# Score products of window attention: lower and upper 64 output partitions in turn instead of one half after the other

### What does this kernel compute?

```python
# attention; xw: (windows, N=64 tokens, DIM=96), 256 windows per sample
qkv = (xw @ qkv_w.T + qkv_b).reshape(-1, N, 3, HEADS, HD).transpose(2, 0, 3, 1, 4)
q, k, v = (qkv[0], qkv[1], qkv[2])
attn = jnp.einsum('bhqd,bhkd->bhqk', q * SCALE, k)
attn = attn + bias[None]                        # and the mask of the shifted windows
attn = jax.nn.softmax(attn, axis=-1)
out = jnp.einsum('bhqk,bhkd->bhqd', attn, v).transpose(0, 2, 1, 3).reshape(-1, N, DIM)
out = out @ proj_w.T + proj_b
...
x = x + attention(_gn(x))
x = x + dynamic_depthwise_conv_7x7(_gn(x))
```

### Which lines change?

The two loops around the score products change places. Before, the three products of the first window (output partitions 0 to 63) were issued, then the three of the second (64 to 127). After, the products alternate between the two windows. The same six products are made, from the same operands into the same places, behind the same wait and ahead of the same signal.

```diff
             def scores(pr, n, ua, i):
                 pe.wait_ge(s_qk, 2 * (ua + 1))
-                for w in range(2):
-                    wi = 2 * (pr % UP) + w
-                    for j in range(PAIRS):
+                for j in range(PAIRS):
+                    for w in range(2):
+                        wi = 2 * (pr % UP) + w
                         last = mm(ps_s[pr % 2][N * w:N * (w + 1), P * j:P * (j + 1)],
                                   q[i][:, j, N * wi:N * (wi + 1)], kk[i][:, wi, :, :].rearrange("c a n -> c (a n)"),
                                   start=True, stop=True)
```

### What did one profiled run look like?

One profiled execution on the slowest core, in us unless ns is written; L12 is line 12 of the kernel. 1 busy time (PEld: TensorE's weight loads), 2 busy tenths in 40 slices (PEclk: granted clock), 3 DMA queues, 4 the chain that ended last, 5 costly groups with the idle time before them and its releaser, 6 DMA issues.

```text
span 3745.0 us, 59266 instructions
## 1 busy us (share of the span) xinstructions
PE 3419.8 (91%) x21848; PEld 2759.1 (74%) x21848; DVE 1452.9 (39%) x3400; ACT 1183.0 (32%) x2134; POOL 875.7 (23%) x1041
## 2 busy tenths in 40 slices
PE   4999939999999999399999998599999999993999
PEld 2777739996666666299977776599966666663999
DVE  4777750004444444600037777400144444443000
ACT  2666600004444444100036665000044444440000
POOL 2555510003332332100035554000033223230000
PEclk9999969997555555599999999799965555556999
DMA  8100222224000002211250003112320000001221
GB/s 141 37 0 0 45 54 59 60 60 73 0 0 0 0 0 45 45 59 59 59 83 0 0 0 72 43 59 59 77 39 0 0 0 0 0 5 35 60 59 56
DMA packets 134174, 135.17 MB, mean 36 GB/s; under 512 B 14958, under 2 KB 118094, under 8 KB 131534
## 3 DMA queue, kind: packets, MB, share of 16 engines
q1 hardware_dynamic: 83406, 108.87, 13.4%
q10 hardware_dynamic: 50688, 25.17, 2.3%
HBM read 105.50 MB, written 30.94 MB: 36 GB/s over the span
## 4 chain that ended last, share of the span: by engine, by line
PE 88%; SPq 4%; DMA 4%; DVE 2%; issue 0%; ACT 0%; ACTq 0%; DVEq 0%
PE bank L921 33%; PE bank L814 19%; PE bank L824 8%; PE bank L845 7%; PE bank L835 6%; PE bank L805 5%; PE bank L796 5%; PE bank L799 5%; DMA x<-in_x 3%; SPq L265 3%; DVE grp L706 1%; DMA band<-diag 1%; SPq L204 1%; SPq L275 0%; SPq L247 0%
## 5 line engine op out<-in xcount | busy, mean ns | idle before, releaser
L921 PE MATMUL bank<-x,band 128*128 128x128 f32 (+1 forms) x5376 | 1227.7, 392 | 171.4 <-DMA band<-diag 171.4
L921 PEld LDWEIGHTS bank<-x,band 128*128 128x128 f32 x5376 | 1226.8, 323 | 173.0 <-issue 172.7
L321 POOL TENSOR_TENSOR s<-s,mx 128x384 f32<-128x384 f32 x512 | 435.7, 851 | 2446.0 <-DVE mx L581 2446.0
L814 PEld LDWEIGHTS bank<-kk,q 96*64 96x64 f32 x6144 | 633.7, 176 | 344.1 <-issue 318.9
L814 PE MATMUL bank<-kk,q 96*64 96x128 f32 x6144 | 793.4, 350 | 19.0 <-DVE s L576 9.4
L576 DVE TENSOR_TENSOR s<-bank,bias 128x384 f32<-128x384 f32 x512 | 285.2, 557 | 718.2 <-PE bank L814 716.5
L746 DVE TENSOR_TENSOR sq<-bank,crow 128x512 f32<-128x512 f32 x96 | 66.4, 691 | 1217.8 <-PE bank L921 1217.8
L327 POOL TENSOR_TENSOR s<-s,rc 128x384 f32<-128x384 f32 x512 | 423.5, 827 | 7.6 <-DVE rc L589 7.6
L393 ACT ACTIVATE s<-s 128x384 f32<-128x384 f32 x512 | 267.0, 522 | 448.0 <-POOL s L321 448.0
L397 ACT ACTIVATE pt<-bank 128x384 f32<-128x384 f32 x512 | 247.7, 484 | 451.0 <-PE bank L824 450.8
L377 ACT ACTIVATE q<-bank,qkb,qkm 96x512 f32<-96x512 f32 x384 | 279.7, 763 | 320.5 <-PE bank L796 320.5
(11 more groups left out here) (106 smaller groups left out, 1532.1 us busy)
## 6 DMA issues: line engine op xcount, KB each, us to landing
band<-diag SPq DMA_DIRECT2D x192, 133.0 KB, 2.6
x<-in_x SPq DMA_DIRECT2D x8, 3072.0 KB, 30.1
out<-sq ACTq DMA_DIRECT2D x96, 256.0 KB, 3.4
band<-diag SPq DMA_DIRECT2D x192, 122.5 KB, 2.8
xc<-in_x SPq DMA_DIRECT2D x12, 1536.0 KB, 18.7
xc<-in_x SPq DMA_DIRECT2D x4, 1344.0 KB, 20.0
diag<-band SPq DMA_DIRECT2D x2, 1596.0 KB, 21.6
diag<-taps SPq DMA_DIRECT2D x4, 563.5 KB
```

The source lines that it names most:

```text
L321: nc.gpsimd.tensor_tensor(s[pr % 4][:], s[pr % 4][:], mx[pr % 4][:].unsqueeze(2).broadcast_to([P, HEADS, N]), ALU.subtract).then_inc(s_sub, 1)
L814: last = mm(ps_s[pr % 2][N * w:N * (w + 1), P * j:P * (j + 1)], q[i][:, j, N * wi:N * (wi + 1)], kk[i][:, wi, :, :].rearrange("c a n -> c ...
L921: last = mm(ps_conv[gi][:, W * cc:W * (cc + 1)], band[i][:, :, K * cc + dx], img, start=(dx == 0), stop=(dx == K - 1))
```

### How fast was the old version?

| what | value |
|---|---|
| median of three runs | 3747.1 us |
| the three runs | 3745.88, 3747.1, 3999.4 us |
| span of the profiled execution | 3745.0 us |
| TensorE matmul busy | 3419.8 us (91% of the span) |
| VectorE, ScalarE, GpSimd busy | 39%, 32%, 23% |
| score products (L814), busy | 793.4 us in 6144 records |
| 200 to 300 us (attention, sample 0): granted clock, score records | 1.00, 372 |
| 1200 to 1300 us (attention, sample 1): granted clock, score records | 0.50, 216 |
| 2100 to 2200 us (attention, sample 2): granted clock, score records | 1.00, 372 |
| 3000 to 3100 us (attention, sample 3): granted clock, score records | 0.50, 227 |
| 200 to 300 us: busy us of TensorE, VectorE, ScalarE, GpSimd | 100.00, 71.45, 68.40, 50.89 |
| 1200 to 1300 us: busy us of TensorE, VectorE, ScalarE, GpSimd | 100.00, 43.55, 42.30, 30.39 |

### Faster or slower?

The edit cost 7.4% of the run time.

The changed kernel took 4025.4 us (median of four, 4023.5 to 4027.1) against 3747.3 us: the ratio is 1.074, with a 95% interval of 1.073 to 1.076. It is slower by 278 us, although at either clock level a pair's score products take less time than before. The kernel before, and one experiment, have now and then an execution about 220 to 250 us longer than the others, and the comparisons leave these out.

A forecast was written before the change was run, and what follows sets the result against it. The prediction took attention as bound by TensorE; score savings of 52 us at full and 110 us at half clock, 162 us together, gave about 3585 us if the clock kept its pattern. It predicted 3590 us, range 3520 to 3830 us.

The forecast's parts named there:

- TensorE sets the pace of attention, so shorter scores shorten the run: Attention: TensorE has no idle time mid-stage, VectorE is busy 71 us in 100 at full clock, so score savings shorten the run.
- Five changes of output partitions in a pair's scores instead of one: Score products of a pair: four more partition changes, each about 0.05 us (full clock) or 0.11 (half), save 0.2 and 0.43 us.
- The sum of 162 us, if the clock keeps its pattern: Attention scores: 256 pairs at each clock save 52 + 110 = 162 us, giving about 3585 us with the clock pattern unchanged.
- Sample 2's stall grows to about 3 us, and it may drop to half clock: Sample 2's image-load wait: TensorE arrives 2 us earlier, the stall grows from 1.03 to about 3 us; half clock possible.
- Sample 0 was left out: Sample 0's attention: the prediction gave no stall or clock drop there; its slow case had only sample 2 dropping.
- The slow outcome: Sample 2's attention drops to half clock: about 3820 us, or 3850 with smaller score gain; slower by over 2%: chance 0.18.
- A price of about 1.85 us per pair for the lost clock: Sample 2's attention at half clock: its 128 pairs cost about 1.85 us more each, 235 us together.

The follow-up runs named there:

- run 103: Not a run label but a time, "made the run 103 us shorter": alternating against old order, VectorE's image-load wait moved later in both, 3123.4 against 3226.0 us.

### Why was the prediction wrong?

The prediction of 3590 us failed at sample 0, which it took for safe, and the cause of the outcome, 4025.4 us, is TensorE's clock. TensorE, made faster, arrives earlier at a wait for the image load near the start of each sample's attention, stands idle for about 4 us in two samples where it had stood idle for 1 us or not at all, and the granted clock drops to 0.50 in that idle time and stays there for the rest of the attention stage. With VectorE's wait for the load moved four pairs later, the same alternating kernel took 3123.4 us instead of 4025.4 and kept the full clock; with the old order and VectorE's work lengthened so that TensorE stalled 3.11 and 2.63 us in those two samples, both fell to half clock without any alternation, and the kernel took 4261.7 us.

The four combinations of order and clock were measured:

| order of the scores | full clock in all four samples | half clock in all four |
|---|---|---|
| lower half first | 3226.0 us (wait moved) | 4261.7 us (stall lengthened) |
| alternating | 3123.4 us (wait moved) | 4025.4 us (the change) |

One sample that drops to half clock costs (4261.7 - 3226.0) / 4 = 259 us in the old order and (4025.4 - 3123.4) / 4 = 225 us in the new. The idle time of the stalls themselves, 26 and 27 us for all four samples, is in these differences. The kernel before had two such samples: 3226.0 + 2 x 259 = 3744 us, and it measured 3747.3. The change loses two more samples, 518 us, and by the trace saves 0.48 us in each of 512 pairs at half clock, 246 us: 3747 + 518 - 246 = 4019 us as an estimate, and it measured 4025.4.

Point by point:

- **TensorE sets the pace of attention, so shorter scores shorten the run: right.** With the clock full in all samples, the alternation made the run 103 us shorter; with it at half in all, 4261.7 - 4025.4 = 236 us.
- **Five changes of output partitions in a pair's scores instead of one, each worth 0.05 us at full and 0.11 us at half clock, so 0.2 and 0.43 us per pair: right, somewhat low.** The traces show 1.08 us becoming 0.81 and 1.96 becoming 1.48, so 0.27 and 0.48 us. At full clock only 103 / 512 = 0.20 us per pair reaches the run's end, in part because TensorE then waits 0.20 us for ScalarE, 54 times in the 64 strips of eight pairs. The Trainium skill, TensorE: Matmul & The Clock Gate, Part 3: Packing small matmuls — row/col tiling, says that products on different column groups run concurrently, with 2.38 times the speed for three groups of 32 columns and 512 moving columns. The traces agree in direction, as the group gets shorter; here, with two groups of 64 and 128 moving columns, it is 1.96 / 1.48 = 1.32 times. Whether the weight load or part of the product itself is hidden wasn't separated.
- **The sum of 162 us, if the clock keeps its pattern: right in size, to the microsecond by luck.** With the alternation only from the second strip of each sample on, in 468 of the 512 pairs, three of five executions took 3583 to 3585 us, which is the 3585 us that this sum gave. The gain at half clock was larger than its term (0.48 us per pair in the trace for 0.43), that at full clock came to the 0.20 us of its term, and fewer pairs alternated; these made up for each other. It was the pattern that didn't hold.
- **"Sample 2's stall grows to about 3 us, and it may drop to half clock": the mechanism was seen, its chance was put too low.** The stall grew from 1.03 to 3.98 us, by 2.95 us and not by 2 (those of samples 1 and 3 grew by 3.25 and 3.15 us), and the sample dropped in the profiled execution. All four executions of the changed kernel lie within 4 us of each other, so it was no rare event. The evidence was at hand: samples 1 and 3 with 8.0 and 4.9 us had dropped, and one of the first three executions before the change was 250 us long.
- **Sample 0 was left out: the step that failed.** It had no stall at the load before, and was taken as safe. But VectorE's copy had ended only 0.05 us ahead of TensorE's arrival there, and the faster scores count in this sample too: 2.45 us in the nine full-clock pairs up to this point and 0.48 us in the first scores, which ran at half clock. That alone makes a stall of nearly 3 us (an estimate from these rows). To it came 0.12 us of an earlier start and 0.92 us in the warm-up products, which took 4.17 us and not 5.09. Together they made a stall of 4.06 us out of none, and a second sample that lost its clock. The slow outcome was therefore priced at 3820 us, for one sample, and came out at 4025, for two.

A price of about 1.85 us per pair for the lost clock, 235 us per sample, was close: 225 us by the table.

The 0.92 us of the warm-up products don't need the new order. The same eight records took 4.11, 4.58 and 4.67 us in three profiled executions of kernels that have the old order at this point, against 5.09 us in the kernel before. In the one of 4.11 us, where the alternation began only with the second strip, TensorE reached the load 1.09 us earlier than before and the load ended 0.77 us later; a stall of 1.87 us followed, sample 0 went to half clock, and the execution took 3806 us where three of the five took 3583 to 3585. So the same code can keep or lose a sample's clock. That the kernel before owes its occasional run of 3999 us to this, in sample 0 or 2, is likely by the size and by its mean granted clock (0.724, against 0.79 in its other executions), but no such execution of it was profiled.

### What carries over to other kernels?

Where the granted clock differs between stages that do the same work, look for the short wait at which it fell, and price the whole stage at the lower level, not the wait. An engine made faster reaches every fixed event (here a load that ends when it ends) earlier, and its wait grows by what was saved up to there, in each repetition, also in those that show no wait now. Also ask how close the samples without a stall are to one: here it was 0.05 us. Moving a wait behind the work that doesn't need it was worth 521 us here in the old order, five times what the reordered products brought at full clock.

### What was unexpected in the hardware?

- A half clock doesn't end by itself in this attention stage. TensorE was busy 100.00 us in 100 and the clock stayed at 0.50 from sample 0's stall to the end of the stage, some 550 us, while the same products at full clock kept it full. The Trainium skill, TensorE: Matmul & The Clock Gate, section What's actually happening, says that the default state is throttled and that activity releases the throttle. For the convolution the traces agree, as the clock rises in it; for attention they don't, if activity is read as the busy share of the profile, and the measurement decides.
- The Trainium skill, TensorE: Matmul & The Clock Gate, section HAM oscillation — how this bites in real kernels, describes waits for a DMA that throttle the clock again, each time for a short stretch of work. The traces agree on the fall and show a far higher price: with the old order and lengthened stalls, those of 3.11 and 2.63 us in samples 0 and 2 took both to half clock, at 259 us per sample.
- Of the stalls at the load that were looked at in all profiled executions, the one of 1.03 us left the clock full; those of 1.87, 2.63, 3.11, 3.98 and 4.06 us and the longer ones were followed by half clock. The fall can come after the wait: behind the stall of 1.87 us, which ended at 98.61 us, the clock was still 1.00 up to 100 us, with TensorE busy again, and at 0.55 on average from 100 to 104 us.
- Early in a run the row of the granted clock can mislead. In the kernel after it shows 1.00 from the start to the stall of sample 0, but the first score products, at 64.68 us, took 1.55 us, as they do at half clock (1.55 us at 1300 us) and not 0.88 us as at full clock from 70 us on. So TensorE was at half clock there, although the row says 1.00. Durations of a product that is known at both levels are the check.
